# A quantized feed-forward kernel: one rescaling moved to ScalarE, a down-weight sum moved ahead in the third turn, and a shorter general form

## What was changed

On ScalarE the helper that rescales one up bank now takes a tile and a group, and is called once more, for tile 1 and group 2, in the third turn. On VectorE that rescaling is gone from the third turn, and `sum_down(1)` stands in its place, at the turn's head and not at its end. On GpSimd the down weights and the split of h of tile 1 now come ahead of the gate and up weights of tile 4. In the general form the rows of the scales are worked out on GpSimd, turn by turn, and not on VectorE for all turns at once; VectorE leaves out one wait in each turn, which ScalarE's wait now stands for, and adds the output in one instruction and not in four.

```diff
@@ GpSimd, regular form
                     gate_up_weights(3)
-                    for m in range(2, FT):
+                    down_weights(1)
+                    h_high(1)
+                    h_low(1)
+                    gate_up_weights(4)
+                    for m in range(3, FT):
                         if m + 2 < FT:
                             gate_up_weights(m + 2)
                         down_weights(m - 1)
@@ GpSimd, general form
-                    pool.wait_ge(scale_rows_made, 1)
                     for m in range(FT):
                         if m >= 1:
                             pool.wait_ge(general_done, m)
+                        pool.tensor_scalar(scale_rows[:], group[:, 0:KT], 1.0, float(GU_GROUPS * m), ALU.mult, ALU.add
+                                           ).then_inc(scale_rows_made, 1)
+                        pool.wait_ge(scale_rows_made, m + 1)
@@ ScalarE
-                def pass_first_up():
-                    bank = gu_bank(0, 1)
-                    act.wait_ge(gu_filled[bank], 2)
-                    act.activation(gu_ps[:, bank, :], gu_ps[:, bank, :], ACT.Copy, scale=r_gu[:, 0, 1, 1:2]
+                def pass_first_up(m, g):
+                    bank = gu_bank(m, 1)
+                    act.wait_ge(gu_filled[bank], g + 1)
+                    act.activation(gu_ps[:, bank, :], gu_ps[:, bank, :], ACT.Copy, scale=r_gu[:, m, 1, g:g + 1]
                                    ).then_inc(gu_passed[bank], 1)
...
                         if m == 2:
                             pass_gate(m - 1, 2)
+                            pass_first_up(1, 2)
                         pass_gate(m, 0)
...
-                            pass_first_up()
+                            pass_first_up(0, 1)
...
-                        act.wait_ge(general_filled, 2 * m + 1)
+                        act.wait_ge(general_filled, 2 * m + 2)
@@ VectorE, regular form
                         if m == 2:
-                            pass_up(m - 1, 2)
+                            sum_down(1)
                             pass_up(m, 0)
                             inner(m - 1)
                             pass_up(m, 1)
...
-                        if m >= 2:
+                        if m >= 3:
                             sum_down(m - 1)
@@ VectorE, general form
-                    settle(dve.tensor_copy(scale_rows[:, 0, :], group[:, 0:KT]))
-                    for done in (1, 2, 4):
-                        settle(dve.tensor_scalar(scale_rows[:, done:2 * done, :], scale_rows[:, 0:done, :],
-                                                 float(GU_GROUPS * done), None, ALU.add))
-                    dve.tensor_scalar(scale_rows[:, 8:FT, :], scale_rows[:, 0:FT - 8, :], float(GU_GROUPS * 8), None,
-                                      ALU.add).then_inc(scale_rows_made, 1)
...
-                        dve.wait_ge(general_filled, 2 * m + 2)
...
-                    for j in OUT_ORDER:
-                        dve.tensor_tensor(x_in[:, j, :], x_in[:, j, :], down_ps[:, j, :], ALU.add).then_inc(out_made, 1)
+                    dve.tensor_tensor(x_in[:], x_in[:], down_ps, ALU.add).then_inc(out_made, KT)
```

More of the change, by code:

```diff
@@ L141, in adaln_ffn @@
         group_rows = sb("group_rows", [P, N_GROUPS], U32)
-        scale_rows = sb("scale_rows", [P, FT, KT], U32)
+        scale_rows = sb("scale_rows", [P, KT], U32)
         odd = sb("odd", [P, 1])
@@ L381, in form @@
                             pool.wait_ge(general_done, m)
+                        pool.tensor_scalar(scale_rows[:], group[:, 0:KT], 1.0, float(GU_GROUPS * m), ALU.mult, ALU.add
+                                           ).then_inc(scale_rows_made, 1)
+                        pool.wait_ge(scale_rows_made, m + 1)
                         for k in range(KT):
-                            gather(general_s[:, k * 2 * P:(k + 1) * 2 * P], s_gu_rows, scale_rows[:, m, k:k + 1],
+                            gather(general_s[:, k * 2 * P:(k + 1) * 2 * P], s_gu_rows, scale_rows[:, k:k + 1],
                                    scales_gathered)
```

## What the kernel has to compute

```python
y = x @ W.T + b + ((x @ A[slot].T) @ B[slot]) * 2.0       # 512 -> 512, rank 16, one adapter per batch
w_gu = s_gu[g_idx] * (q_gu - (z_gu[g_idx] + 1))           # 512 x 2752, 4-bit, groups of 128 rows
gate, up = split(y @ w_gu, 2)                             # 1376 columns each
h = silu(gate) * up
w_d = s_d[g_idx_d] * (q_d - (z_d[g_idx_d] + 1))           # 1376 x 512, 4-bit
out = x + h @ w_d
```

## The kernel as it stood

| | |
|---|---|
| time, median of 3 runs | 99.45 us (99.08 to 99.68) |
| the profiled execution | 99.63 us, its span 97.8 us (cores 96.5 to 97.8) |
| TensorE matmuls busy | 85.1 us, 87% |
| VectorE busy | 74.2 us, 76%, 146 instructions |
| ScalarE busy | 59.1 us, 60%, 95 instructions |
| GpSimd busy | 43.6 us, 45%, 54 instructions |
| share of the chain that ended last | TensorE 56%, VectorE 16%, DMA 14% |

### Profiler output for the unedited kernel

How to read it: one execution, slowest core, us unless ns; L and a number is a source line. 1 busy time by engine, 2 the same in 40 slices (tenths; PEclk the granted TensorE clock), 3 DMA queues, 4 the chain that set the end, 5 groups by cost and what they waited for, 6 DMA issues and landing times.

```text
span 97.8 us, 1220 instructions; the slowest of 8 cores (96.5 to 97.8 us)
## 1 busy us (share of the span) xinstructions
PE 85.1 (87%) x354; PEld 65.7 (67%) x354; DVE 74.2 (76%) x146; ACT 59.1 (60%) x95; POOL 43.6 (45%) x54
## 2 busy tenths in 40 slices
PE   0049999999899999999999999999999999999600
PEld 0037788787688778678586777778788877677300
DVE  0160897699389897999999998999989688795900
ACT  0551842200278767859688797988878796785000
POOL 1067233071400238685847475584755546182000
PEclk9999999999999999999999999999999999999997
DMA  1899999478993000000000000000000000000470
GB/s 53 229 167 290 313 287 284 135 160 137 230 260 104 0 3 0 0 0 0 0 3 0 0 7 0 0 0 0 0 0 3 0 7 0 0 0 3 166 253 13
DMA packets 4712, 7.60 MB, mean 78 GB/s; under 512 B 1024, under 2 KB 2272, under 8 KB 4704
## 3 DMA queue, kind: packets, MB, share of 16 engines
q1 hardware_dynamic: 3520, 5.35, 20.7%
q10 hardware_dynamic: 864, 1.12, 4.4%
q0 software_dynamic: 320, 1.05, 3.7%
HBM read 6.46 MB, written 1.05 MB: 77 GB/s over the span
## 4 chain that ended last, share of the span: by engine, by line
PE 56%; DVE 16%; DMA 14%; issue 4%; SPq 4%; ACT 1%; DVEq 0%
PE psum L874 19%; PE psum L877 17%; DMA q_gu_sb<-q_gu 14%; PE psum L891 8%; PE psum L899 8%; PE psum L852 3%; DVE x_in L729 3%; DVE gu_sum L609 3%; DVE psum L662 2%; DVE q_gu_sb L593 2%; SPq L274 2%; DVE h_in L671 1%; DVE d_sum L617 1%; DVE q_d_sb L599 1%; SPq L248 1%
## 5 line engine op out<-in xcount | busy, mean ns | idle before, releaser
L874 PE MATMUL psum<-y_hi,gu_w 128*128 128x512 f32 (+1 forms) x88 | 36.0, 409 | 0.4 <-DVE psum L662 0.3
L877 PE MATMUL psum<-y_lo,gu_w 128*128 128x512 f32 (+1 forms) x88 | 34.7, 395 | 0.0
L662 DVE TENSOR_SCALAR psum<-psum,ratios 128x512 f32<-128x512 f32 (+1 forms) x32 | 23.6, 755 | 3.1 <-PE psum L877 2.8
L432 ACT ACTIVATE psum<-psum,ratios 128x512 f32<-128x512 f32 (+1 forms) x33 | 21.4, 667 | 4.0 <-PE psum L877 3.9
L451 ACT ACTIVATE psum<-psum,ratios 128x512 f32<-128x512 f32 x34 | 20.5, 661 | 2.5 <-PE psum L899 2.5
L874 PEld LDWEIGHTS psum<-y_hi,gu_w 128*128 128x128 f32 (+1 forms) x88 | 16.3, 186 | 7.6 <-DVE psum L662 2.2
L877 PEld LDWEIGHTS psum<-y_lo,gu_w 128*128 128x128 f32 (+1 forms) x88 | 16.4, 186 | 3.4
L325 POOL TENSOR_SCALAR gu_w<-gu_sum 128x1024 fp32r<-128x1024 uint8 (+1 forms) x11 | 11.4, 1034 | 16.1 <-DVE gu_sum L609 16.0
L891 PE MATMUL psum<-x_hi,d_w 128*128 128x512 f32 (+1 forms) x44 | 17.3, 396 | 0.0
L899 PE MATMUL psum<-x_lo,d_w 128*128 128x512 f32 (+1 forms) x44 | 17.2, 394 | 0.0
L333 POOL TENSOR_SCALAR d_w<-d_sum 128x512 fp32r<-128x512 uint8 (+1 forms) x11 | 6.9, 630 | 14.5 <-DVE d_sum L617 14.4
(11 more groups left out here) (57 smaller groups left out, 86.9 us busy)
## 6 DMA issues: line engine op xcount, KB each, us to landing
x_in<-xT SPq DMA_DIRECT2D x4, 256.0 KB, 7.8
wc_in<-wcT ACTq DMA_DIRECT2D x4, 256.0 KB, 7.6
outT<-x_in SPq DMA_DIRECT2D x4, 256.0 KB, 2.6
q_gu_sb<-q_gu SPq DMA_DIRECT2D x4, 192.0 KB, 8.6
q_gu_sb<-q_gu SPq DMA_DIRECT2D x2, 304.0 KB, 5.6
q_d_sb<-q_d SPq DMA_DIRECT2D x2, 224.0 KB, 5.2
zw_gu<-z_gu SPq DMA_DIRECT2D x1, 256.0 KB, 12.8
zw_gu<-z_gu SPq DMA_DIRECT2D x1, 192.0 KB, 12.4
```

The source lines that it names most:

```text
L432: act.activation(gu_ps[0:n, bank, :], gu_ps[0:n, bank, :], ACT.Copy, scale=r_gu[0:n, m, 0, g:g + 1]).then_inc(gu_passed[bank], 1)
L662: dve.tensor_scalar(gu_ps[0:n, bank, :], gu_ps[0:n, bank, :], r_gu[0:n, m, 1, g:g + 1], None, ALU.mult).then_inc(gu_passed[bank], 1)
L874: pe.matmul(out, w, y_hi[:, g, :], start=(g == 0), stop=False, skip_group_check=(g > 0))
L877: pe.matmul(out, w, y_lo[:, g, :], start=False, stop=True, skip_group_check=(g > 0)).then_inc(gu_filled[bank], 1)
```

## Expected

TensorE was taken to set the time, a matmul each 0.23 us, moved only by banks freed too late. Removing 0.5 us of the first wait and 0.1 us of the second turns 99.45 into 98.9 us, range 98.3 to 99.6.

## Measured

The kernel now needs 2.4% less time.

The kernel after takes 97.19 us (median of 4 runs, 96.99 to 97.29), the kernel before 99.56 us beside it: the ratio is 0.9755, with a 95% interval of 0.9714 to 0.9796. The spans of the eight cores fell from 96.5 to 97.8 us to 94.2 to 95.2 us.

What follows compares the result with a forecast made beforehand.

Steps and rivals of the forecast that it cites:

- The instructions taken from the general form aren't executed, and I count nothing for them: Shortening the general form, which these inputs never run, was priced at nothing.
- the tail is fixed: The kernel's end keeps its length, so about 0.6 us gained in the loop stays in the total.
- The first wait of TensorE: Fourth turn, TensorE starting at 41.78 instead of 41.35 behind the up bank's rescaling: the wait goes, 0.5 us.
- The second wait: TensorE's late start at 47.81, behind the next turn's rescaling: costs 0.3 to 0.4 us, a third returns, 0.1 us.
- Contention with GpSimd: VectorE's next gate and up sum slowed beside GpSimd's moved down weights and h split: 0.4 us, held by the gap.
- The forecast's way to 100.0 us: VectorE's sum waits out GpSimd's whole 1.29 us subtraction, rescaling slips past 42.2: 100.0 us; chance of slower 0.13.

## Review

### Why the prediction was right and wrong

The forecast was 98.9 us, with a range of 98.3 to 99.6; measured were 97.19 us against 99.56 us, a ratio of 0.9755. The direction was right, the size 0.6 us where 2.4 us came.

**The main cause of the outcome** is a part of the change that the forecast priced at nothing: the instructions taken out of VectorE's general form, which these inputs never run. Before, an 8 KB load of VectorE's instructions started 0.3 to 0.9 us after its last operation, while the output was being stored. It took 0.9 to 2.2 us on one of the 16 DMA engines that carry the output, and that engine's remaining output packets of 2 KB, 16 of them on the slowest core, came only after it. The time from VectorE's last operation to the span's end was 4.2 us in the median of the cores, and is 2.7 us now; SyncE's wait for the stores fell from 2.8 to 4.0 us to 1.7 to 2.1 us. With the new general form alone the kernel took 98.55 us, a ratio of 0.987; with 18 unused instructions put back into VectorE's general form the changed kernel took 98.68 us, a ratio of 0.990 in place of 0.9755. With those 18 instructions and VectorE held back until the output had landed, it took 97.72 us, against 97.67 us with the same hold and no added instructions: it is the load's meeting with the output that costs 1.5 us. By itself it costs nothing that the times show, and 0.3 to 0.4 us at most by the last wait of SyncE in the two traces.

**The step that failed.** "The instructions taken from the general form aren't executed, and I count nothing for them", and with it "the tail is fixed". What the runs showed in its place is that the new general form alone is worth 1.3 us (98.55 us, a ratio of 0.987), and that the tail shrank by 1.5 us. Two things in the profile of the kernel before could have warned: the queue of instruction packets is listed on the page (5 packets of 8 KB), and the end took 4.8 us on the slowest core although a store needed 2.6 us from issue to landing. The last store was issued at 93.06, so it should have been in by 95.7, and 2.1 us up to 97.8 were left without an owner; the same reckoning leaves 0.5 us in the kernel after. The Trainium skill (Runtime: NRT & Kernel Launch, section "Instruction fetch mechanics") says that a taken branch whose target isn't in the window held by the engine makes it fetch the target page before it goes on. The regular form ends in a jump over the whole general form, and no run shows whether its target lay in the window. A load does follow at once when the code jumped over is 135 instructions long, and not when it is 117 or 126. That the engine needed it before it could go on isn't shown: where VectorE was held back, the load started after the span had ended. The same section calls the cost of crossing a 16 KiB boundary of the program mostly hidden; this load cost 1.5 us beside the output.

**The first wait of TensorE, right.** The forecast took 0.5 us for the late start at 41.78, behind the rescaling of the fourth turn's up bank that a slow down-weight sum had held up. After the change the matmuls go through there in steps of 0.23 us, with no late start: 0.43 us of wait and 0.11 us of a slow first matmul are gone. The rescaling began at 40.67, and not near 40.2 as forecast, which was still early enough.

**The second wait, undersized.** For the late start at 47.81 the forecast took back 0.1 us of 0.3 to 0.4 us, arguing that TensorE asks earlier as well. It was 0.38 us (0.27 us late, 0.11 us slow), and all of it went. The rescaling it waits for starts at 46.27 in place of 46.99, so VectorE is 0.72 us ahead, TensorE only 0.30 us (47.24 in place of 47.54, when it could have gone on). VectorE had shed a pass of 0.75 us, and its next unpack no longer collided with GpSimd (0.34 us, 0.77 us before). The two waits, 0.54 and 0.38 us, make nearly all of the 0.95 us that the loop on the slowest core became shorter; with the new order of the loop alone the kernel took 98.9 us, a ratio of 0.990, or 1.0 us.

**ScalarE, right.** The forecast had it take one more rescaling and still finish the gate bank at 36.9. It took the extra pass of 0.65 us at 35.69, finished the gate bank at 36.92, and no matmul was late for it.

**Contention with GpSimd, right in kind, larger in size.** The forecast allowed 0.4 us for the gate and up sum beside GpSimd's down weights; the two passes took 0.7 us more than undisturbed ones, and the gap held that too. The forecast's way to 100.0 us, the sum waiting out the 1.29 us subtraction as well, didn't happen: VectorE got in between two GpSimd operations, and the sum was done at 40.74 while the subtraction had begun at 40.56.

### What to carry to other kernels

Set what the end of a kernel takes, from the last operation to the end of the span, against the landing time of its last store; if more is left, look in the DMA view for a trickle after the block of output and for an instruction packet inside it. Code that is never run can cost time, as it can move a load of instructions into the stores: here 18 instructions made 1.5 us, 9 made none, so test such a thing by padding the unused branch. Where that code can't be shortened, holding the engine until the stores have landed takes the load out of their way, here at a price of about 0.3%, which lies within the intervals.

### What the runs showed of the hardware that was not expected

- An 8 KB instruction packet took 0.3 to 0.6 us in quiet moments of the kernel after, and 0.9 to 2.2 us amid the output of the kernel before. Why it is that slow there isn't settled; the records only show one output packet fewer under way while it lasted (15.4 against 16.3 in the mean on core 6), so that its DMA engine seems to have carried no output meanwhile.
- The effect is a step: 0, 9 and 18 added instructions gave ratios of 0.9755, 0.9755 and 0.9903. With 9 the packet came 1.1 to 1.4 us after the span's end. Where exactly the step lies, and whether the length of the jump or the place of its target in the program sets it, wasn't tried.
- The late load wasn't needed for the last instructions of the kernel: with VectorE held back and the 18 instructions in place, it started 0.3 to 0.6 us after the span had ended, on all eight cores.
